# Rescheduling the seam between the attention stage and the tile loop of a routed FFN kernel

### Which function is being tuned?

```python
h = _layernorm(x, axis=-1) * (1 + ca) + sa
x = x + ga * _L0_attn_ref(h, Wq, Wk, Wv, Wo, rel_bias)   # softmax(q k^T/4 + bias) v, then Wo
h = _layernorm(x, axis=-1) * (1 + cb) + sb
x = x + gb * _L0_ffn_ref(h, Wg, W1, W2, W3)
...
# _L0_ffn_ref, xt = x as rows
scores = xt @ Wg.T
topk_scores, topk_idx = jax.lax.top_k(scores, 2)
gate = jax.nn.silu(jnp.einsum('td,ehd->teh', xt, W1))
up = jnp.einsum('td,ehd->teh', xt, W2)
y = jnp.einsum('teh,edh->ted', gate * up, W3)
# the two chosen experts' y, weighted by their scores and summed
```

### What does the change do?

The slots of batch 6 and its first three stores are computed and issued ahead of `inverse_residue` in the last slot of attention, the other five behind it; three rows of tiles are loaded at the end of the first block instead of eight, the rest at the start of the second. In the second block VectorE does only the gating of the last attention output ahead of tile 0; the residual, the statistics and the root (now without ScalarE, by an integer first guess and four refinements) go into the loop, one step to a tile, and all of batch 7's routing moves seven tiles or more later. Of the final sums, batch 0 alone is begun inside the loop, one operation to a tile; before, three batches were done whole there.

```diff
-NC, NSLICE, RING, FLIGHT = len(HCH), 4, 8, 6
+NC, NSLICE, RING, FLIGHT, AHEAD = len(HCH), 4, 8, 6, 3
...
-                for i in range(RING):
+                for i in range(AHEAD):
                     first = sp.value_load(k.off_i[0:1, i:i + 1], min_val=0, max_val=NROWS - P)
                     sp.dma_start(k.rows[:, i, :], rows_dram[bass.ds(first, P)]).then_inc(k.rows_in[i], 16)
...
                     for h in range(2):
+                        if h and (b, p) == (B - 1, NP - 1):
+                            find_slots(b - 1)
+                            send(b - 1, (0, 1, 2))
                         if h and outputs:
                             inverse_residue(b, p - 1)
...
-                    if b >= 1 and p == 7:
+                    if b >= 1 and p == 7 and b < B - 1:
                         find_slots(b - 1)
-                        send(b - 1, (0, 1) if b < B - 1 else range(2 * NT))
+                        send(b - 1, (0, 1))
+                    if (b, p) == (B - 1, NP - 1):
+                        send(b - 1, range(3, 2 * NT))
...
-        PAIRS = ((0, 1), (2, 3), (4, 5, 6), (7,))
+        PAIRS = ((0,), (1, 2, 3), (4, 5, 6), (7,))
...
-        R_TURN, R_GATE, R_BACK, R_RANK = 3, 5, 7, 10
-        R_BEST, R_HOT, R_TAKE, R_PLACE = 7, 8, 9, 12
-        R_FIND, R_SEND, R_TABLE = 10, 11, 14
-        PADS, LOADS = 28, 10
-        EARLY_OUT = 3
+        R_NORM, R_TURN, R_GATE, R_BACK, R_RANK = 7, 10, 12, 14, 17
+        R_BEST, R_HOT, R_TAKE, R_PLACE = 14, 15, 16, 19
+        R_SEND, R_TABLE = 19, 21
+        PADS, LOADS = 35, 10
...
-                for i in range(RING, TILES):
+                for i in range(AHEAD, TILES):
...
-                    sp.wait_ge(y_sent[i % RING], 16 * (i // RING))
+                    if i >= RING:
+                        sp.wait_ge(y_sent[i % RING], 16 * (i // RING))
...
-                high_rows(0)
-                routed_root()
...
+                def root_start():
+
                     dve.wait_ge(k.r_stats, B)
                     for t in range(NT):
                         ins = nc.vector.bn_aggr(k.mv2[:, t, :], k.stats2[:, t, :])
-                    ins.then_inc(k.r_aggr, 1)
+                    step(ins)
+                    step(nc.vector.tensor_scalar_add(temp, var, EPS))
+                    step(nc.vector.tensor_copy(shift, temp.bitcast(I32)))
+                    step(nc.vector.tensor_scalar(inv.bitcast(I32), shift, -0.5, float(HALF_BITS), ALU.mult, ALU.add))
...
-                residual()
+                gate_attention()
                 low_rows(0)
                 for i in range(TILES + 1):
...
-                    if i == 0:
+                    if i == 1:
+                        residual()
+                    if i == 2:
+                        row_stats()
+                    if i == 3:
+                        root_start()
+                    if 4 <= i < 8:
                         refine_root()
+                    if i == 8:
+                        root_done()
...
-                    if i == TILES - EARLY_OUT:
+                    if i == TILES - 2:
                         dve.wait_ge(in_gate, 16)
                         dve.wait_ge(in_x1, 16 * L)
-                    if TILES - EARLY_OUT <= i < TILES:
-                        finish(i - (TILES - EARLY_OUT))
-                for b in range(EARLY_OUT, B):
-                    finish(b)
+                        add_pair(0)
+                    if i == TILES - 1:
+                        gate_pair(0)
+                add_base(0)
+                for b in range(1, B):
+                    add_pair(b)
+                    gate_pair(b)
+                    add_base(b)
```

More of the change, by code:

```diff
@@ L32 @@
 EPS = 1e-5
+HALF_BITS = 3 * (127 << 23) // 2
 HCH = [(0, 128), (128, 128), (256, 96)]
@@ L1630, in _, with normalise @@
                 nc.gpsimd.memset(hidden[:, :, HF:], 0.0).then_inc(filled, 1)
[L1631 to L1635, removed]
+                def normalise():
+                    pool.wait_ge(k.r_refined, B)
+                    for t in range(NT):
+                        ins = nc.gpsimd.tensor_scalar(xn[:, t, :], x_out[:, t, :], k.root[:, t:t + 1],
+                                                      k.nmr2[:, t:t + 1], ALU.mult, ALU.add)
+                    ins.then_inc(k.r_norm, 1)
                 def send(j):
@@ L1648, in _ @@
                 for i in range(TILES):
+                    if i == R_NORM:
+                        normalise()
                     if R_SEND <= i < R_SEND + 2 * NT:
@@ L1677, in weigh @@
                                          scale=y_rows[:, i % RING, D:D + 1]).then_inc(y_ready, 1)
[L1679 to L1684, removed]
                 def routed_tokens():
@@ L1732, in step, with gate_attention @@
                     dve.wait_ge(chain, steps[0])
-                def residual():
+                def gate_attention():
                     dve.wait_ge(k.wo_mm, at(L, 1, 1))
@@ L1739, in residual @@
                                             ).then_inc(k.xm_ready, 1)
+                def residual():
                     dve.wait_ge(k.xm_ready, at(L, 1, 1))
@@ L1742, in residual, with row_stats @@
                                             ALU.add).then_inc(k.x1_ready, 1)
+                def row_stats():
                     dve.wait_ge(k.x1_ready, at(L, 1, 1))
@@ L1746, in residual @@
                     ins.then_inc(k.r_stats, 1)
+                mean, var = k.mv2[:, :, 0], k.mv2[:, :, 1]
+                inv, temp, shift = k.root[:, :], k.root_t[:, :], k.nmr2[:, :]
+                def root_start():
                     dve.wait_ge(k.r_stats, B)
@@ L1749, in residual, with root_done @@
                         ins = nc.vector.bn_aggr(k.mv2[:, t, :], k.stats2[:, t, :])
-                    ins.then_inc(k.r_aggr, 1)
+                    step(ins)
+                    step(nc.vector.tensor_scalar_add(temp, var, EPS))
+                    step(nc.vector.tensor_copy(shift, temp.bitcast(I32)))
+                    step(nc.vector.tensor_scalar(inv.bitcast(I32), shift, -0.5, float(HALF_BITS), ALU.mult, ALU.add))
                 def refine_root():
[L1754 to L1762, removed]
+                    step(nc.vector.scalar_tensor_tensor(out=temp, in0=var, scalar=EPS, in1=inv, op0=ALU.add, op1=ALU.mult))
+                    step(nc.vector.scalar_tensor_tensor(out=temp, in0=temp, scalar=-0.5, in1=inv,
+                                                        op0=ALU.mult, op1=ALU.mult))
+                    step(nc.vector.scalar_tensor_tensor(out=inv, in0=temp, scalar=1.5, in1=inv, op0=ALU.add, op1=ALU.mult))
+                def root_done():
+                    nc.vector.scalar_tensor_tensor(out=shift, in0=mean, scalar=-1.0, in1=inv,
+                                                   op0=ALU.mult, op1=ALU.mult).then_inc(k.r_refined, 1)
                 def best_experts():
@@ L1829, in late_segments, with late_before @@
                     step(nc.vector.tensor_tensor(k.left[:, NE:], k.upto7, k.upto6, ALU.subtract))
+                def late_before():
                     step(nc.vector.tensor_tensor(before, c_before, k.left.unsqueeze(1).to_broadcast([1, 2 * NE, 2 * NE]),
@@ L1838, in late_order, with late_past @@
                     step(nc.vector.tensor_tensor(k.gap, k.gap, k.first[:, 0:2 * NE], ALU.subtract))
+                def late_past():
                     step(nc.vector.tensor_tensor(
@@ L1845, in late_experts, with late_numbers @@
                     step(nc.vector.tensor_reduce(k.exp_f[:, 0:LATE], past, mybir.AxisListType.X, ALU.add))
+                def late_numbers():
                     step(nc.vector.scalar_tensor_tensor(out=k.exp_f[:, 0:LATE], in0=past[:, :, NE - 1],
@@ L1854, in late_offsets, with late_sums, late_rows @@
                                                  ALU.mult))
+                def late_sums():
                     step(nc.vector.tensor_reduce(k.off_f[:, 0:LATE], past, mybir.AxisListType.X, ALU.add))
+                def late_rows():
                     step(nc.vector.scalar_tensor_tensor(out=k.off_at[:, 0:LATE], in0=k.off_f[:, 0:LATE],
@@ L1877, in hidden_out, with add_pair @@
                     nc.vector.tensor_copy(hidT[:, i % 2, :], ps[:, HIDT, 0:NC * P]).then_inc(hid_t_ready, 1)
-                def finish(b):
+                def add_pair(b):
                     j = [b in of for of in PAIRS].index(True)
@@ L1882, in finish, with gate_pair @@
                     if b >= 2:
-                        dve.wait_ge(pair_gated, b - 1)
-                    base = x1[:, b] if b < L else x_out[:, :, :]
+                        dve.wait_ge(out_ready, b - 1)
                     nc.vector.tensor_tensor(summed[:, b % 2], y_in[:, b, :, 0, :], y_in[:, b, :, 1, :],
                                             ALU.add).then_inc(pair_added, 1)
+                def gate_pair(b):
                     dve.wait_ge(pair_added, b + 1)
@@ L1890, in finish, with add_base @@
```

(26 more changed lines are left out.)

### Where does the old version spend its time?

How to read it: one execution, slowest core, us unless ns; L and a number is a source line. 1 busy time by engine, 2 the same in 40 slices (tenths; PEclk the granted TensorE clock), 3 DMA queues, 4 the chain that set the end, 5 groups by cost and what they waited for, 6 DMA issues and landing times. The chain is left out here.

```text
span 1243.3 us, 20205 instructions
## 1 busy us (share of the span) xinstructions
PE 1146.6 (92%) x5632; PEld 650.1 (52%) x5632; DVE 928.6 (75%) x2543; ACT 731.2 (59%) x1210; POOL 739.4 (59%) x594
## 2 busy tenths in 40 slices
PE   4779999999999999999999999999999996899994
PEld 1345444544554464446444644464446443899993
DVE  4566896788678959885888589858985885565667
ACT  4526767566656656665766576756665663444441
POOL 0104765567766767675867586857685774364442
PEclk9779999999999999999999999999999998899996
DMA  6834464355454445553655364435463572143227
GB/s 189 256 79 105 110 146 117 93 129 117 115 125 115 112 108 128 126 129 78 149 134 117 73 164 115 116 96 136 113 147 94 117 203 75 53 130 79 63 66 222
DMA packets 110662, 150.34 MB, mean 121 GB/s; under 512 B 16605, under 2 KB 54766, under 8 KB 110474
## 3 DMA queue, kind: packets, MB, share of 16 engines
q1 hardware_dynamic: 102010, 138.03, 45.5%
q0 software_dynamic: 4320, 8.92, 2.1%
q10 hardware_dynamic: 4224, 2.10, 0.6%
HBM read 34.46 MB, written 14.82 MB: 40 GB/s over the span
## 5 line engine op out<-in xcount | busy, mean ns | idle before, releaser
L675 POOL TENSOR_TENSOR half_sum<-probs 128x1024 f32<-128x1024 f32 x126 | 299.1, 2374 | 204.4 <-ACT probs L829 196.7
L1004 DVE CUSTOM_DVE_ANT_0 ps<-ps,bias_qk 128x512 f32<-128x512 f32 x512 | 344.6, 715 | 69.2 <-PE ps L1314 65.4
L829 ACT ACTIVATE probs<-ps 128x1024 f32<-128x1024 f32 x256 | 257.3, 1022 | 51.1 <-DVE ps L1015 50.7
L1396 PE MATMUL ps<-probs,v_sb 128*64 128x512 f32 x1024 | 261.4, 611 | 0.0
L1015 DVE TENSOR_TENSOR ps<-ps,bias_kq 128x218 f32<-128x218 f32 (+1 forms) x512 | 198.3, 439 | 73.8 <-PE ps L1379 73.5
L680 POOL TENSOR_TENSOR key_sum<-half_sum 128x512 f32<-128x512 f32 x126 | 183.1, 1453 | 51.5 <-PE ps L1416 42.1
L1367 PE MATMUL ps<-qa,kab 128*128 128x512 f32 x512 | 169.8, 433 | 23.3 <-ACT probs L829 18.8
L1379 PE MATMUL ps<-qb,kab 128*128 128x512 f32 x512 | 154.0, 402 | 0.0
L1314 PEld LDWEIGHTS ps<-k_bf,q_bf 64*128 64x128 bf16 x512 | 24.5, 93 | 184.1 <-DVE row_max L1004 118.9
L1655 POOL DMA_INDIRECT y_dram<-y_sb,rows x71 | 68.6, 966 | 84.8 <-ACT y_sb L1676 82.1
L662 POOL TENSOR_TENSOR residue<-sums,inv_sum 128x512 f32<-128x512 f32 x63 | 80.4, 1277 | 60.3 <-ACT inv_sum L845 60.3
(11 more groups left out here) (249 smaller groups left out, 1936.6 us busy)
## 6 DMA issues: line engine op xcount, KB each, us to landing
kab<-k_hi SPq DMA_DIRECT2D x128, 256.0 KB
qa<-q_hi SPq DMA_DIRECT2D x256, 128.0 KB
kab<-k_lo SPq DMA_DIRECT2D x128, 128.0 KB
qb<-q_lo SPq DMA_DIRECT2D x128, 128.0 KB
rows<-rows_dram SPq DMA_DIRECT2D x71, 65.0 KB, 1.9
x_in<-x SPq DMA_DIRECT2D x16, 256.0 KB, 3.3
y_in<-y_dram SPq DMA_DIRECT2D x8, 512.0 KB, 6.8
bias_qk<-line_bf_dram SPq DMA_DIRECT2D x1, 3584.0 KB, 14.5
```

The source lines that it names most:

```text
L675: nc.gpsimd.tensor_tensor(half_sum[:, :], pr[:, 0:2, :].rearrange("p t s -> p (t s)"), pr[:, 2:4, :].rearrange("p t s -> p (t s)"), ALU.ad ...
L829: nc.scalar.activation(probs[:, p % 2, h, kt:kt + 2, :], ST[:, kt:kt + 2, :], ACT.Exp).then_inc(p_ready, 1)
L1004: nc.vector.tensor_tensor_reduce(out=MX[:, i % 2, :], in0=MX[:, i % 2, :], in1=bias_qk[:, (2 * p + h) % H, off:off + S], scale=1.0, scalar ...
L1396: ins = nc.tensor.matmul(PV[rows(h), :], v_sb[:, kt, n * DK:(n + 1) * DK], probs[:, p % 2, h, kt, :], start=kt == 0, stop=kt == NT - 1)
```

### What were the times without the change?

| what | value |
|---|---|
| the profiled execution: time, span | 1245.14 us, 1243.3 us |
| busy: PE, DVE, ACT, POOL | 92%, 75%, 59%, 59% |
| PE busy and granted clock, 1045 to 1055 us | 1.36 of 10 us, 0.78 |
| the same, 1055 to 1062 us | 0.53 of 7 us, 0.50 |
| the same, 1062 to 1066 us | 4.00 of 4 us, 0.50 |
| the same, 1147 to 1190 us (plain tiles) | 43.00 of 43 us, 1.00 |
| the same, 1106 to 1120 us | 12.19 of 14 us, 0.88 |
| the same, 1219 to 1230 us | 6.83 of 11 us, 0.75 |
| DVE busy, 1147 to 1190 us (62 instructions, three to a tile) | 26.57 us |
| slot computation of batch 6 on POOL | from 1032.22 to 1034.34 us |
| starts of the stores of batch 6 | 1034.85, 1036.21, 1038.87, 1040.39, 1041.71, 1043.98, 1045.51, 1046.77 us |
| first instruction of the second block | 1058.83 us |
| first product of tiles 0, 1, 2, 3 | 1062.04, 1064.03, 1066.64, 1069.24 us |
| DVE, batch by batch at the end: starts of the first of three operations | 1229.64, 1231.70, 1233.75, 1238.44 us |

### What was predicted before the run?

The prediction took a chain of batch 6's last store and eight row loads to hold the second block, and VectorE's sums to set the end. Terms 10.6 + 1.7 + 0.9 + 2.5 + 0.5 = 16.2 us; 1228 us, range 1224 to 1234.

### Did it help?

Change in run time: -1.3%.

The changed kernel takes 1227.34 us (median of 4, 1225.95 to 1228.69) beside 1244.17 us for the kernel before: a ratio of 0.9869, 95% interval 0.9851 to 0.9887, or 16.8 us less (14.1 to 18.5 us by the interval). The profiled execution took 1227.59 us with a span of 1225.5 us.

A forecast was written before the change was run, and what follows sets the result against it.

The forecast's parts named there:

- the five terms: Whole kernel: gains of 10.6, 1.7, 0.9, 2.5 and 0.5 us, summed to 16.2 us.
- The wait ahead of the second block: Between attention and second block: early stores and three loads start the block near 1048.2 instead of 1058.83, 10.6 us.
- SyncE's third load: At the boundary: three row loads end at 1047.6 us, and the second block starts near 1048.2.
- The room for the early stores: End of attention: slots found in GpSimd's 6.99 us idle stretch; inverse residue about 1 us late, within available slack.
- VectorE's work behind the first low half: Second block's start: leaving 1.75 us of residual, statistics and aggregation behind the first low half brings it forward 1.7 us.
- The step that failed: Before tile 0: the first low half, and TensorE's first tile product with it, comes sooner by 1.7 us.
- The clock of the first tiles: First three tiles: TensorE's gap shrinks from 15 to about 4 us, so the 0.9 us half-clock cost mostly goes.
- The loop: Tile loop: 0.7 to 0.8 us left per tile, steps of 0.6 to 1.1 us roughly cancel; 0.5 us gained.
- the strongest case against: Loop: some 30 routing tiles each 0.6 us longer, 18 us lost, about 1246 us; slower by over 0.2% given 0.02.
- The end: Final sums: last tile store about 4 us sooner, but VectorE's seven batches at 2.06 us set the end; 2.5 us gained.
- the half clock: End of the loop: three whole sums hold TensorE 2.19 us and more, and half clock follows.

### Why was the prediction right, and where its terms were off?

The time forecast was 1228 us; 1227.34 us was measured, a gain of 16.8 us where 16.2 were summed up. The main cause is the seam between attention and the tile loop. With the early stores and the three row loads alone put into the kernel before, it took 1232.0 instead of 1244.3 us, 12.3 of the 16.8 us. The hit is in part luck: by the traces the whole change gains 19.4 us from the end of attention to the last sum, and four of the five terms came out larger than forecast: 12.2, 1.2, 1.3, 1.8 and 2.9 us, in the order of the paragraphs below on the wait, VectorE's work, the clock, the loop and the end, where 10.6, 1.7, 0.9, 0.5 and 2.5 us were summed up.

**The wait ahead of the second block.** The forecast was that the block would start 10.6 us sooner, because the last store of batch 6 lands sooner and five loads fewer stand behind it. It started 10.64 us sooner (1058.83 to 1048.19). The mechanism was right, and undoing its parts shows that they make one chain. TensorE's last product to the block's start takes 0.28 us with both, 4.88 us with eight loads, 6.95 us with late stores, 12.46 us with neither, and 12.47 us in the kernel before. What would come last at the boundary was off, and that the size of 10.6 us was met is luck. SyncE's third load was forecast to end after TensorE, which would have left 1.8 us from TensorE's last product to the block's start. It ended at 1046.80 us and TensorE at 1047.91. From VectorE's `place`, from which the slots can be found, to the end of the third load the forecast has 22.5 us (1025.14 to 1047.6); it took 20.2 us (1026.61 to 1046.80), as the slots took 1.6 instead of 2.2 us, the three loads 2.6 instead of 3.0, and the stores with the inverse residue 13.3 instead of 14.7. Measured from TensorE's last product, the wait shrank by 12.19 us, so this term was 1.6 us too small. That attention ended 1.55 us later in this one execution hid it. The Trainium skill, in "DMA: Bandwidth & Descriptors", section "Anatomy of one DMA — SWDGE (gpsimd) path", gives a DMA about 2 us of fixed cost, most of it until the write is confirmed. The trace agrees: in the kernel before SyncE began the row loads 2.4 us after GpSimd was through with its last store (1047.73 to 1050.17).

**The room for the early stores.** That GpSimd idles while the slots are known held: it computed the slots from 1026.69 us. The inverse residue was forecast to be about 1 us late and hardly was: it starts 8.65 us after the last key sum, and 8.61 us before the change. VectorE's last attention output was computed from 1042.07 to 1042.76 us, in the middle of a run of products from 1040.50 to 1047.91 us that shows no gap.

**VectorE's work behind the first low half.** The forecast was 1.7 us. VectorE's low half did come 1.85 us sooner after the block's start (2.69 to 0.84 us), but TensorE's first product only 1.18 us (3.21 to 2.03). Behind VectorE's end at 1049.32 us TensorE lets 0.7 us pass before its next transpose, which the chain of waits calls issue. The step that failed is that TensorE would follow VectorE at once, as it did before within 0.14 us; 0.5 us is missing. From the first transpose to the second it is 1.65 or 1.66 us in all six kernels that leave VectorE this little, at either clock, and 2.91 us in the two with the longer VectorE work. So something else bounds it there. In the code TensorE loads the first tile's expert number into a register between the two transposes, after VectorE's gating; that this is the bound was not tried.

**The clock of the first tiles.** The forecast was 0.9 us, because TensorE's idle gap would shrink and its clock stay up; tiles 0 to 3 took 5.88 instead of 7.20 us, 1.3 us. The granted clock was 0.50 (1.2 GHz) from 1062 to 1067 us before, after 12.6 us in which TensorE did nothing, and 1.00 in the changed kernel. With eight row loads, and so a block start 4.88 us after the last product, it was 0.52 at the first tiles, which took 7.05 us. But this gain is not certain in each execution. With the seam left as changed and only the three whole sums put back at the end of the loop, the gap was the same (2.33 us to the first tile, 2.31 in the changed kernel), and yet the clock was 0.56 there and tiles 0 to 3 took 6.55 us; with only the loads for the sums issued eight tiles later the clock stayed up and they took 5.91 us. So the gain in tiles 0 to 3 is 0.7 us in one of these three traces and 1.3 us in two. The Trainium skill, in "TensorE: Matmul & The Clock Gate", section "What's actually happening", has the same two levels, 1.2 GHz for an idle TensorE and 2.4 GHz for a busy one. The traces agree on the levels.

**The loop.** The forecast was 0.5 us net, and 18 us lost in the strongest case against, by steps larger than VectorE's slack in a tile. Nothing of the kind happened: tiles 3 to 21, which carry most of the steps, took 40.34 us against 40.78, and in all eight traces they lie at 40.22 to 40.36 us with the changed loop and at 40.78 or 40.79 without. Tiles 21 to 42 gained 1.3 us in the two traces, because a stall of 3.6 us in tiles 22 to 24 went and 2.3 us more were lost in tiles 31 to 39. Issuing the loads for the sums eight tiles later, so that they meet the stores of batch 7 again, made a stall of 2 us at tile 32, and yet the kernel took 1226.6 us: what is lost here to the queues is moved about by such shifts, and hardly changed. The kernel with the seam alone, whose loop is that of before, took 49.06 us here, 1.0 us less than the 50.03 us of before, so beside its trace only 0.3 us of the 1.3 us is left. Why the sum is what it is stays open.

**The end.** The forecast was that the last tile store comes about 4 us sooner but only 2.5 us of it count, as VectorE's seven sums in a row take over. The traces give 2.9 us (2.42 us at the last tile and 0.52 us behind it), with the last tile store 4.9 us sooner counted from tile 69, and the mechanism is there: before, batch 7 waited 2.56 us for its read-back; after, it waits for nothing. But with three whole sums put back into the loop the kernel took 1228.3 us, only 0.9 us more, or 1.21 us from tile 69 to the last sum. The last tile began 3.73 us after the one before it in that run and 4.40 us in the kernel before; there the granted clock also fell (0.75 from 1219 to 1230 us) where it kept 0.96 in the run with the sums put back (1202 to 1214 us). The forecast took the half clock to follow from TensorE's wait for VectorE. It need not: before, TensorE waited 2.19 us and the clock fell; with the seam alone changed and the same end as before, it waited 3.43 us, the last tile began 5.64 us after the one before it, and the clock stayed at 1.00 through that tile. From tile 69 to the last sum that trace has 23.9 us, the kernel before 23.7, the changed kernel 20.7. So the term is 1.2 to 3.1 us, with and without a fall of the clock, and why the same sums hold the last tile by 1.8 to 3.7 us stays open.

**How exact the parts are.** The seam alone (12.3 us) and everything but the seam (6.7 us: 1236.98 beside 1243.69) add up to 19.0 us where the whole change gave 16.8. From the end of attention to the last sum the traces give 13.6, 7.0 and 19.4 us. Each has one trace only. Attention, ahead of all of this, ended 1.55 us later in the trace of the changed kernel than in that of before, and nearly all of that is not the change's: two stretches at the lower clock cost 3.08 us, the way to GpSimd's third half sum was 1.64 us shorter, and only 0.08 us lies behind its last half sum, where the change acts. So 16.8 us by the medians and 19.4 us by the traces are both measured, and the interval of the first (14.1 to 18.5 us) bears the chance in attention.

### What carries over to other kernels?

Where two stages meet in a boundary that all engines reach together, follow back what each engine does last before it: stores that another engine waits for belong as early as their data allow, and loads of which the next stage needs only the first few belong mostly behind the boundary. Such a chain stops paying where the busiest engine becomes the last to arrive, here after 12.2 us. At a drain, count what remains for every engine: the last tile store came 3.6 us sooner without the three whole sums in the loop, and was worth 1.2 us, because another engine's row of work then set the end.

### What did the runs show of the hardware that was not expected?

TensorE's clock can fall in the middle of a dense stage, in some executions and not in others. One interval between two of GpSimd's half sums (L679) takes 5.26 to 5.50 us in six batches of the changed kernel's trace and 6.86 or 6.87 us in the other two; in two of the other kernels' traces one batch has the long one, in the remaining five none, always at the same place of the batch. The windows, with columns as above, show why; the first three rows are a batch with the long interval, the last is the same place of the next batch:

```profile
412.00:414.00 2.00, 0.89 (x4) 0.67 (x4) 1.99 (x6) 1.59 (x2) 1.44 (x5) 1.00 0.38 87
414.00:415.00 1.00, 1.00 (x6) 0.20 (x4) 1.00 (x5) 0.46 (x1) 0.41 (x1) 0.75 0.00 0
415.00:416.00 1.00, 1.00 (x6) 0.09 (x2) 0.37 (x1) 0.00 (x0) 1.00 (x1) 0.50 0.03 8
...
536.00:537.00 1.00, 1.00 (x6) 0.10 (x4) 0.95 (x4) 0.10 (x2) 0.83 (x1) 1.00 0.00 0
```

```profile
413.11 0.72 PE L1373 MATMUL ps<-qa,kab 128*128 128x512 f32 x2 [1.57 <-ACT probs L835]
...
414.23 1.75 PE L1422 MATMUL ps<-key_sum,minus_ones 128*64 128x512 f32 x4
```

The granted clock falls to 1.2 GHz at about 414.5 us and is back by 418 us; the four products of L1422 take 1.75 us there and 1.08 us in the next batch. TensorE had waited 1.57 us just ahead of it, and waits as long in the next batch, which keeps the clock. Each fall costs 1.54 us, a tenth of what this change is worth.

In the seam and at the end of the loop the same holds: the clock fell after a shorter pause of TensorE and stayed up after a longer one. With 2.3 us between its last product of attention and the first tile, and one transpose in it, the clock stayed up in two traces (that of the changed kernel and that with the loads for the sums issued later), with tile products of 0.32 us each, and fell in a third (with three whole sums in the loop), with 0.49 us each. With the seam alone changed the gap was 3.5 us and the products took 0.49 us too. At the last tile the clock fell in the kernel before, where TensorE had waited 2.19 us, and stayed up with the seam alone changed, where it had waited 3.43 us. In the next fence the first row is the kernel before, the second the seam alone, both from the last tile's first product on:

```profile
1221.00:1224.00 3.00, 2.69 (x10) 2.63 (x11) 2.93 (x6) 0.47 (x1) 0.07 (x1) 0.53 1.09 367
1208.00:1211.00 3.00, 2.23 (x15) 2.02 (x15) 2.93 (x6) 0.83 (x2) 0.00 (x0) 1.00 1.08 360
```

So a difference below about 1.5 us between single executions of such a kernel can be the clock alone.
